# A gated cross-attention and feed-forward block: five sequences of attention ahead of the first up-projection, in place of four, with a new order on every engine

## The edit

Sequence 4 moves ahead of the first `up`. In this beginning, scores are made one sequence ahead instead of two: the projection, the inverse sums and the second norm's transposes get banks of their own, so banks 0 to 3 hold only scores, and the projection of one sequence is issued while the next one's exponentials are due. There is one `probs` tensor for two. Both normalisations move from DVE to ACT (with `-mean * rnorm` from POOL), the first sines and the weight tables from POOL to DVE. Queries and keys are transposed into one 640 columns wide PSUM view and leave it by one copy. For sequences 0 to 4 the widening of the inverse sums by POOL is replaced by 16 small matmuls with a broadcast operand. All splits of W1 move behind the start of `up(0)`. `UNITS_IN` of the team 0 periods becomes that of the later teams. The order of the first loads changes.

```diff
-WARM_UP = 9
+WARM_UP = 7
-UNITS_IN = {4: (0, 5, 5, 1, 1), 5: (1, 3, 0, 1, 0), 6: (1, 3, 0, 1, 0), 7: (1, 3, 0, 1, 0), 8: (1, 3, 0, 1, 0),
-            9: (2, 4, 1, 1, 1), 10: (1, 4, 1, 1, 1), 11: (1, 4, 1, 1, 1), 12: (1, 4, 1, 1, 0),
+UNITS_IN = {5: (2, 4, 1, 2, 0), 6: (1, 4, 1, 2, 0), 7: (1, 4, 1, 2, 0), 8: (1, 4, 1, 1, 0),
+            9: (2, 4, 1, 2, 0), 10: (1, 4, 1, 2, 0), 11: (1, 4, 1, 2, 0), 12: (1, 4, 1, 1, 0),
...
 # ACT
-                nc.scalar.activation(q_t[:, :], ps[:, FRONT, :], ACT.Copy).then_inc(q_copied, 1)
-                act.wait_ge(k_transposed, f + 1)
-                nc.scalar.activation(k_t[:, :], ps[:, key_bank(f), 0:P], ACT.Copy).then_inc(k_copied, 1)
+                nc.scalar.activation(qk_t[:, :], ps_qk_t, ACT.Copy).then_inc(qk_copied, 1)
...
-            for f in range(1, TILES):
+            for f in range(1, TILES + 1):
                 exponentials(f, (0,))
-                copy_inv(f - 1)
-                exponentials(f, (1, 2))
+                if f >= 2:
+                    normalise_x2(f - 2)
+                exponentials(f, (1,))
+                normalise(f + 2)
+                if f < TILES:
+                    copy_qk(f + 1)
+                exponentials(f, (2,))
                 if f >= 2:
                     copy_x2_t(f - 2)
                 exponentials(f, (3,))
-                if f + 2 < TILES:
-                    copy_qk(f + 2)
-                split_w1_hi(f - 1)
+                copy_inv(f)
...
             for i in range(FC):
                 activate(0, i)
                 if i + W0_RING < FC:
                     split_w0_hi(i + W0_RING)
-                if i in (2, 8, 10):
-                    split_w1_hi(TILES + 1 + (2, 8, 10).index(i))
-                if i == EARLY_TRANSPOSE:
-                    copy_qk(TILES)
+                if i == NEXT_TRANSPOSE:
+                    copy_qk(TILES + 1)
+                if i in (1, 2, 4, 7, 9, 11, 12, 13):
+                    split_w1_hi((1, 2, 4, 7, 9, 11, 12, 13).index(i))
 # DVE
             def first_period(f):
-                if f + 1 < TILES:
-                    mask_and_max(f + 1, (0, 1))
-                divide(f - 1)
-                turn_probs(f, (0,))
-                ...
+                mask_and_max(f, (0, 1))
+                if f:
+                    divide(f - 1)
+                mask_and_max(f, (2, 3))
+                turn_probs(f, (0, 1))
+                if f < TILES:
+                    moments(f + 3)
                 turn_probs(f, (2,))
-                add_attention(f - 1)
+                if f:
...
+                    add_attention(f - 1)
+                    sum_x2(f - 1)
+                invert(f)
                 turn_probs(f, (3,))
-                invert(f)
-                sum_x2(f - 1)
-                variance_x2(f - 1)
-                normalise_x2(f - 1)
+                if f:
+                    variance_x2(f - 1)
 # PE
             def transpose_inv_sum(f):
...
                 for n in range(PER_GROUP):
                     cols = slice(n * P, (n + 1) * P)
-                    last = nc.tensor.transpose(ps[:, BACK, cols], inv_wide[:, cols], ident[:, :])
+                    if f > TILES:
+                        last = nc.tensor.transpose(ps[:, inv_bank(f), cols], inv_wide[:, cols], ident[:, :])
+                    else:
+                        for g in range(GROUPS):
+                            h = g * PER_GROUP + n
+                            last = nc.tensor.matmul(ps[g * HD:(g + 1) * HD, inv_bank(f), cols],
+                                                    inv_sum[:, h:h + 1].to_broadcast([P, HD]), ident[:, :],
+                                                    start=True, stop=True)
...
             def first_period(f):
                 if f:
-                    project(f - 1)
+                    pe.wait_ge(divided, f)
+                if f < TILES:
+                    transpose_qk(f + 1)
                 if f >= 2:
                     transpose_x2(f - 2)
-                if f + 2 < TILES:
-                    transpose_qk(f + 2)
-                    keep_warm(1)
-                    scores(f + 2)
-                else:
-                    keep_warm(2)
+                if f:
+                    project(f - 1)
+                if f < TILES:
+                    scores(f + 1)
+                    keep_warm(1 if f else 2)
                 transpose_inv_sum(f)
                 apply_values(f)
...
-            transpose_qk(1)
-            scores(1)
+            keep_warm(4)
             pe.wait_ge(w_out_landed, 16)
-            for f in range(TILES):
+            for f in range(TILES + 1):
                 first_period(f)
-            project(TILES - 1)
-            transpose_x2(TILES - 2)
-            keep_warm(4)
             transpose_x2(TILES - 1)
             up(0)
```

More of the change, by code:

```diff
@@ L225, in value_banks, with project_bank, inv_bank, x2_bank @@
             return ps[:, first:first + BLOCKS, 0:PER_GROUP * BLOCK]
-        def key_bank(f):
-            return FFN if f < TILES else BACK
+        def project_bank(b):
+            return EARLY_PROJECT if b < TILES else BACK
+        def inv_bank(f):
+            return FRONT if f < TILES else BACK
+        def x2_bank(b):
+            bank, first = (EARLY_X2, D // 2) if b < TILES else (FRONT, 0)
+            return ps[:, bank, first:first + D // 2].bitcast(FP16)
         def halves_of(tensor):
@@ L299, in _ @@
             load_keys(2)
+            sp.dma_start(gates[:, 0:1], g_xattn.partition_broadcast(P)).then_inc(gates_landed, 16)
+            sp.dma_start(gates[:, 1:2], g_ffn.partition_broadcast(P)).then_inc(gates_landed, 16)
             load_w0(1)
             load_w0(2)
+            for b in range(TILES, X_RING):
+                load_x(b)
+            load_ctx(TILES)
             for n in range(W1_PARTS // 2):
                 load_w1(n)
+            load_ctx(TILES + 1)
+            load_keys(3)
+            load_ctx(TILES + 2)
             sp.dma_start(bias0[:, :], bias0_in).then_inc(bias_landed, 16)
             sp.dma_start(bias1[:, :], bias1_in.partition_broadcast(P)).then_inc(bias_landed, 16)
-            for b in range(TILES, X_RING):
-                load_x(b)
             for n in range(W1_PARTS // 2, W1_PARTS):
                 load_w1(n)
[L310 to L314, removed]
+            load_keys(4)
+            load_ctx(TILES + 3)
+            load_keys(5)
             load_keys(6)
+            load_keys(7)
             for p in range(RAW_RING, RAW_RING + PAIRS):
                 load_w0(p)
-            load_keys(7)
+            load_keys(8)
+            turn(0)
+            load_keys(9)
             load_w0(PAIRS + RAW_RING)
             load_w0(PAIRS + RAW_RING + 1)
-            turn(0)
-            load_keys(8)
             turn(1)
-            load_keys(9)
             load_keys(10)
@@ L410, in period @@
                 widen(f)
-                if f > TILES:
-                    x2_inverse_root(f - 1)
-                unpack_hidden(team, refills[2:3])
+                x2_inverse_root(f - 1)
                 if up_behind(f) is None and f + 2 < SEQS:
                     inverse_roots(f + 2)
-                unpack_hidden(team, refills[3:])
+                unpack_hidden(team, refills[2:])
             nc.gpsimd.memset(ident[:, :], 0.0).then_inc(const_zeroed, 1)
@@ L429, in _ @@
             pool.wait_ge(const_made, 4)
[L430 to L442, removed]
-            rope(1)
[L444 to L448, removed]
-            for f in range(1, TILES):
-                widen(f)
-                x2_inverse_root(f - 1)
+            for c in range(3):
+                inverse_roots(c)
+            rope(1)
+            for f in range(TILES):
+                rope(f + 2)
+                if f:
+                    x2_inverse_root(f - 1)
+                inverse_roots(f + 3)
+            rope(TILES + 2)
             x2_inverse_root(TILES - 1)
[L453 to L456, removed]
             unpack_hidden(0, range(HIDDEN_RING))
-            for f in range(TILES, SEQS):
+            for f in range(TILES + 1, SEQS):
                 period(f)
@@ L480, in copy_inv @@
                     act.wait_ge(divided, f)
-                nc.scalar.activation(inv_sum_t[:, :], ps[:, BACK, :], ACT.Copy).then_inc(inv_copied, 1)
+                nc.scalar.activation(inv_sum_t[:, :], ps[:, inv_bank(f), :], ACT.Copy).then_inc(inv_copied, 1)
             def exponentials(f, groups):
@@ L485, in exponentials, with normalise_x2 @@
                     act.wait_ge(masked, HEADS * f + h + 1)
-                    row = probs_of(f)[:, h * P:(h + 1) * P]
+                    row = probs[:, h * P:(h + 1) * P]
                     nc.scalar.activation(row, row, ACT.Exp, bias=minus_max[:, f % 2, h:h + 1], scale=-1.0,
                                          accum_out=prob_sum[:, f % 2, h:h + 1]).then_inc(exped, 1)
+            def normalise_x2(b):
+                u = b % 2
+                act.wait_ge(x2_shift_made, b + 1)
```

(106 more changed lines are left out.)

252 lines of the change are left out of this document (106 added, 146 removed).

## The program it belongs to

```python
# x (16, 128, 512), ctx (16, 128, 128); 16 query heads and 4 key heads of 32
q = rms_norm(layernorm(x)) * q_norm_w;  k = rms_norm(ctx) * k_norm_w;  v = ctx
q, k = rope(q), rope(k)                       # q*cos + rotate_half(q)*sin
scores = where(causal, q @ k.T / sqrt(32), -1e30)
x = x + tanh(g_xattn) * (softmax(scores) @ v) @ w_out.T
X = layernorm(x).astype(float16)              # 2048 tokens x 512
D = gelu(X @ W0.T + bias0).astype(float16)    # W0 (2048, 512)
x = x + tanh(g_ffn) * (D @ W1.T + bias1).astype(float16)
```

## Where the time went without the edit

| | |
|---|---|
| median of three runs | 434.58 us (432.76, 434.58, 434.7) |
| the profiled execution: time, span | 430.71 us, 428.9 us |
| PE busy | 392.3 us (91%) |
| DVE busy | 294.1 us (69%) |
| ACT busy | 202.1 us (47%) |
| POOL busy | 160.1 us (37%) |
| chain that ended last | PE 55%, DVE 15%, ACT 11%, POOL 10%, issue 7% |

### Profiler output for the unedited kernel

How to read it: one execution, slowest core, us unless ns; L and a number is a source line. 1 busy time by engine, 2 the same in 40 slices (tenths; PEclk the granted TensorE clock), 3 DMA queues, 4 the chain that set the end, 5 groups by cost and what they waited for, 6 DMA issues and landing times.

```text
span 428.9 us, 8868 instructions
## 1 busy us (share of the span) xinstructions
PE 392.3 (91%) x3190; PEld 280.3 (65%) x3190; DVE 294.1 (69%) x1069; ACT 202.1 (47%) x677; POOL 160.1 (37%) x186
## 2 busy tenths in 40 slices
PE   8468866999999889989999999999999999999996
PEld 3244433478776555668877667678866766788884
DVE  5877745688978777979845886799747584562112
ACT  1625666276665547633373663733385361333000
POOL 5472111161946466515213745607024621010330
PEclk9758967999999999999999999999999999999999
DMA  6993000214204120133500132133610000220001
GB/s 194 290 385 131 18 21 6 98 61 150 98 2 139 50 72 2 42 90 110 169 29 18 57 116 71 57 117 99 199 51 2 27 25 26 75 98 2 24 24 49
DMA packets 33467, 35.28 MB, mean 82 GB/s; under 512 B 3216, under 2 KB 26896, under 8 KB 33296
## 3 DMA queue, kind: packets, MB, share of 16 engines
q1 hardware_dynamic: 32704, 34.62, 25.0%
q10 hardware_dynamic: 720, 0.10, 0.1%
HBM read 30.52 MB, written 4.19 MB: 81 GB/s over the span
## 4 chain that ended last, share of the span: by engine, by line
PE 55%; DVE 15%; ACT 11%; POOL 10%; issue 7%; DMA 1%; ACTq 0%; POOLq 0%; DVEq 0%
PE ps L928 22%; PE ps L951 13%; ACT probs_even L487 7%; PE ps L898 7%; PE ps L891 6%; POOL qk_sin L364 4%; DVE probs_t L632 2%; POOL qk_roped L376 2%; POOL qk_roped L372 2%; PE ps L875 2%; PE ps L863 2%; DVE w_lo L691 2%; DVE probs_even L622 1%; DVE w_lo L676 1%; DVE x_normed L670 1%
## 5 line engine op out<-in xcount | busy, mean ns | idle before, releaser
L951 PE MATMUL ps<-w_hi,hidden 128*128 128x512 f32 x256 | 108.2, 423 | 0.4 <-issue 0.4
L928 PE MATMUL ps<-x_t,w_hi 128*128 128x512 f32 x256 | 100.5, 392 | 1.4 <-ACT x_t L493 1.4
L951 PE MATMUL ps<-w_lo,hidden 128*128 128x512 f32 x256 | 100.2, 391 | 0.0
L928 PE MATMUL ps<-x_t,w_lo 128*128 128x512 f32 x256 | 99.7, 390 | 0.0
L487 ACT ACTIVATE probs_even<-probs_even,minus_max 128x128 f32<-128x128 f32 x224 | 86.6, 389 | 18.1 <-DVE minus_max L622 18.1
L401 POOL CAST hidden<-hidden 128x512 fp32r<-128x512 f16 x64 | 44.9, 714 | 91.8 <-ACT hidden L501 56.3
L501 ACT ACTIVATE hidden<-ps,bias 128x512 f16<-128x512 f32 x64 | 44.0, 688 | 70.4 <-PE ps L928 70.4
L898 PE MATMUL ps<-w_out,mixed_t 128*128 128x512 f32 x128 | 62.6, 635 | 3.1 <-DVE mixed_t L643 3.1
L951 PEld LDWEIGHTS ps<-w_hi,hidden 128*128 128x128 f32 x256 | 48.4, 189 | 15.7 <-issue 6.0
L676 DVE TENSOR_TENSOR w_lo<-w_raw,w_hi 128x512 fp32r<-128x512 f32 x64 | 53.2, 833 | 6.1 <-ACT w_hi L516 4.4
L928 PEld LDWEIGHTS ps<-x_t,w_hi 128*128 128x128 f32 x256 | 48.0, 188 | 12.5 <-ACT x_t L493 1.7
(11 more groups left out here) (70 smaller groups left out, 458.2 us busy)
## 6 DMA issues: line engine op xcount, KB each, us to landing
w_raw<-in_w_t SPq DMA_DIRECT2D x40, 512.0 KB, 4.0
x_ring<-in_x SPq DMA_DIRECT2D x16, 256.0 KB, 2.8
out<-x_ring SPq DMA_DIRECT2D x16, 256.0 KB, 2.0
ctx_ring<-in_ctx SPq DMA_DIRECT2D x16, 64.0 KB, 2.5
w_out<-in_w_out_t SPq DMA_DIRECT2D x1, 1024.0 KB, 10.7
keys_ring<-in_ctx SPq DMA_DIRECT2D x16, 64.0 KB, 2.0
keys_ring<-in_ctx SPq DMA_DIRECT2D x16, 48.0 KB, 1.8
keys_ring<-in_ctx SPq DMA_DIRECT2D x16, 32.0 KB, 2.2
```

The source lines that it names most:

```text
L928: last = nc.tensor.matmul(ps[:, FFN + f % 2, :], half[:, f % W0_RING, k, :], x_t[:, k, :], start=(k == 0 and half is w0_hi), stop=(k == KC ...
L951: last = nc.tensor.matmul(ps[:, FFN + t % 2, :], hidden[:, c % HIDDEN_RING, f % CHUNK, :], half[:, f * D:(f + 1) * D], start=(f == 0 and h ...
```

## Expected

PE was taken as nearly full from up(0) on, with ACT setting the pace of the beginning. 5 + 4 + 4 us, less a little, gave 13 us off 434.6, so 421.5 us, between 413 and 430 us.

## On the chip

The edit saved 5.3% of the run time.

The changed kernel takes 409.9 us (median of four runs, 409.22 to 410.37) against 433.67 us of the kernel before (429.6 to 434.7, four runs). The ratio is 0.9467, with a 95% interval of 0.9402 to 0.9533: 23 to 24 us faster. The two profiled executions differ by 20.3 us (430.71 and 410.37 us; spans 428.9 and 408.6 us).

A forecast was written before the change was run, and what follows sets the result against it.

The forecast's parts named there:

- the four terms of the forecast, 5, 4, 4 and 0 to -1 us: Earlier up(0) 5 us, sequence 4's work leaving the full part 4, even down units 4, W1 splits in up(0) 0 to 1 lost.
- up(0) starts at about 79 us, 5 us earlier.: Beginning: first exponentials at about 15 us, then five sequences of 12 to 12.5 us, put up(0) 5 us earlier.
- The old cost of 13.75 us a sequence: Beginning of the kernel before: a sequence's cost, read from projections starting at 60.39 and 74.14 us.
- That ACT would set the pace: Beginning: exponentials 6.3 us, copies and norms 3, inverse sums' wait and copy about 2.5: 12 us; PE's loop about 11.
- Of sequence 4's work, about 4 us leave the full part.: Behind up(0): of sequence 4's about 8 us dense on PE, the projection stays behind and 4 us leave.
- The even spread gives team 0 the density of the later teams: about 4 us.: Team 0's down units behind up(0): even spread removes gaps, 2.4 us in 140 to 160 us against 0.2 later; about 4 us.
- 0 to 1 us lost, as all W1 splits now fall in up(0).: In up(0): with all W1 splits there, ACT gets some 27 us of work for about 29 us; 0 to 1 us lost.
- The strongest way to the other side: half clock, PE's loop of 16 us.: Beginning at half clock: PE's loop 16 us, up(0) at 96 us holding the W1 splits, 439 us; chance of slower 0.07.

## Afterwards

### Why the prediction was right in direction and too small in size

The forecast was 421.5 us, between 413 and 430 us; the kernel took 409.9 us, below the range. The direction and the places were right, the sizes were not.

**The main cause.** Three steps brought the 5.3%. With the new orders but only four sequences ahead, the kernel took 0.978 of the time before (419.73 against 429.49 us on one chip). With the fifth sequence ahead, but the down units behind `up(0)` still in uneven portions of 12, 5, 5 and 10, the ratio was 0.963 (414.5 us on the same chip). With even portions of 9, 8, 8 and 7 it is 0.947 (409.9 us). So the new orders gave 2.2%, the fifth sequence 1.5% and the even spread 1.6%, each with an uncertainty of about 1%. The new orders made the beginning shorter. The fifth sequence lies in what was, with four, a tail of 10.5 us between the last division and `up(0)` in which ACT and DVE had little to do (4.5 and 3.7 us); it put the first `up` step off by 2.0 us only (74.73 to 76.77 us). It and the even spread made the down stage behind 14.8 us shorter in the traces (77.17 to 62.39 us), of which some 6 us, an estimate, are the lower clock (0.92) of the one execution with four ahead. Four sequences ahead with an even spread were not tried. With some 14.5 us a period for the chain, as before, five periods would take about 72 us however the units lie, so little should come of it; this is an estimate.

In the traces the four terms of the forecast, 5, 4, 4 and 0 to -1 us, came to 7.1, 3.6, 7.0 and +1.2 us; with 1.4 us elsewhere that is 20.3 us, against the 13 us that were forecast.

**"up(0) starts at about 79 us, 5 us earlier."** It started at 76.77 us, 7.1 us earlier. The forecast let the first exponentials start at 15 us, as before, and gave a sequence 12 to 12.5 us, which makes 75 to 77.5 us and not 79; what the rest was for is not said. The first exponentials came at 17.93 us, 2.9 us later than before, and from there `up(0)` was 58.8 us away, 11.8 us a sequence, with 11.0 us in the middle ones. So the time of a sequence was put too long, and the late start hid a part of that. The old cost of 13.75 us a sequence, from which the forecast started, was too long as well: it is the longest of three distances between projections, 12.7 us in the mean. That ACT would set the pace, with the projection beside the exponentials, was right for the two middle periods: from 40 to 61 us the chain of waits has, for each sequence, the exponentials, copies, norms and the wait for the inverse sums, and no projection. Around the first and the last projection (32.65 to 37.20 and 65.91 to 70.96 us) it is still in the chain. What was not seen is a second reason why the old order was slow: the transposes of the second norm's result were queued behind the projection, and ACT's copy of them stood ahead of the last four exponentials of the next sequence. Swapping those two calls in the kernel before gave 0.7% (0.9932, 0.9882 to 0.9983); in the trace `up(0)` started 5.0 us earlier, 1.5 us of it by a first projection that ran faster ahead of any swapped call (3.70 for 5.40 us). ACT waited in program order: it had the inputs of its next exponentials and stood 3.3 us, from 48.67 to 51.98 us, for a copy that came ahead of them. The Trainium skill's page "TensorE: Matmul & The Clock Gate", in the paragraph "Engine queue depths" of its section "Architectural detail: the array is 16× 32×32, not 1× 128×128", calls the queues of ACT and DVE strict FIFO, and this wait of ACT agrees. The clock had a part too: from 20 to 76 us it was 0.93 in the mean, and 0.74 before. How much of the 7.1 us is the clock's was not separated; the four projections together took 17.3 us in place of 19.4 us.

**"Of sequence 4's work, about 4 us leave the full part."** Right: transposes, scores, inverse sums and values of one sequence take 3.6 us from start to start where PE is dense in the kernel before (0.47, 1.10, 0.59 and 1.43 us).

**"The even spread gives team 0 the density of the later teams: about 4 us."** This is the step that failed most. The mechanism was right, the size was 7 us: team 0's down stage shrank by 10.55 us (72.94 to 62.39 us), and 3.6 of them are the work. The 4 us rested on one 20 us stretch with 2.4 us of idle time against 0.2 us; carried over a stage of 73 us that difference alone is nearly 8 us. The two whole stages stood in the same trace: with the same 32 units, 72.94 us for team 0 and 62.62 us for the next one, 10.3 us for the work and the density together, where the forecast had 8. Over the whole stage PE was idle 5.9 of 72.94 us, against 1.1 of 62.62 us one team later, and matmuls' busy times overlap, so that a gap is longer than its idle time. Counted from start to start, attention in the periods of sequences 5 to 8 cost about 9 us each beside its 5 down units, and about 7.5 us each one team later. That the chain itself did not get shorter was shown: the changed kernel with 12, 5, 5 and 10 units in place of 9, 8, 8 and 7 took 414.5 us (ratio 0.9627), with a period of 5 units of 16.3 us (135.07 to 151.38 us), and its stage took 67.11 us instead of 62.39 us. These 4.7 us, 1.7 of them idle time and 3.0 longer matmuls at a clock of 0.95, do not make up the 7 us; where the others come from is not shown. With four sequences ahead and the units of before, the new orders left PE 7.5 us idle in this stage, more than the 5.9 us of the old ones: they closed none of its gaps.

**"0 to 1 us lost, as all W1 splits now fall in up(0)."** This term was wrong in sign: nothing was lost. ACT was busy 26.5 of 31.08 us, as reckoned, and PE had no idle time at all; the stage was 1.2 us shorter than before, 0.8 us of it idle time that `up(0)` had before.

**The strongest way to the other side: half clock, PE's loop of 16 us.** It did not happen. From 20 to 76 us the granted clock was 0.93 on average, and of the four projections two took 3.65 us, the others 4.75 and 5.24 us. Without the matmuls that only fill PE's waits the changed kernel took 411.37 us (ratio 0.9478, 0.9399 to 0.9556), and with a clock of 0.79 over the same stretch `up(0)` started 2.0 us later in its trace, so even there the pace nearly held.

**What the sum had no term for.** Some 3 us of the measured difference are in no pair of stages. The executions of the kernel before differ, and the longer ones show a lower clock: on one chip one took 428.48 us at a mean clock of 0.968 and another 432.78 us at 0.959. The profiled one, from which the rows were read, took 430.71 us, below the median of 433.67 us; this is the luck of one execution, not a work of the change. The changed kernel's four runs lie at 0.981 to 0.985 and within 1.2 us. The trace shows the two levels where a stretch lies wholly in one (0.50 and 1.00 from 60 to 80 us in steps of 2 us). The same page of the Trainium skill, in its section "What's actually happening", names two states, 1.2 and 2.4 GHz, and the trace agrees; the values between are means over a stretch that holds both. That the 3 us come from this was not tested; two more filling matmuls in each of two periods of the kernel before gave 0.9956, with an interval that reaches 1.0004.

**What stays open.** How the 9.2 us by which `up(0)` starts earlier with the new orders and four sequences (83.90 to 74.73 us) divide further. The one swap, tried in the kernel before, gave about 3.5 us in its trace. Leaving the widening of the inverse sums to POOL in the changed kernel, behind the rotary products, cost 4.5 us by the medians (414.4 us, ratio 0.9638), of which 1.6 us showed ahead of `up(0)` in its trace; 1.8 us showed in `up(0)`, at a clock of 0.94, but the kernel with uneven units had the same there with nothing changed ahead of it. The norms' move to ACT, the single copy of queries and keys and the load order were not tried alone, and what the higher clock of the beginning gave was not separated.

### What to carry to other kernels

Look for the stretch ahead of a dense phase in which one result runs alone through engine after engine; a further piece of independent work put there can cost far less than its own length (2.0 us for 11 here), and it lightens the dense phase by all it did. In the dense phase give each step enough filling to cover the latency of the chain beside it, evenly: a chain of 14.5 us with 5 us of filling and 7.5 us of its own work on PE leaves gaps, however full its neighbours are. When such a gap is to be sized, compare the whole stage with the stage that it is to become, from start to start (here 72.94 and 62.62 us in one trace), and measure a pace over every sequence, not over one pair.

### What the runs showed of the hardware

In a stage that is otherwise full, waits of 1.7 to 1.8 us went with a lower granted clock: team 0's down stage had 0.92 on average with four sequences ahead and 0.95 with uneven units, and 1.00 in the changed kernel, where no wait was over 0.8 us. With uneven units the clock was 0.50 from 140 to 142 us and from 156 to 158 us, each time a few microseconds behind such a wait. Just behind one of them the value matmuls took 1.89 us in place of 1.34 us, behind the other 1.39 us. So a gap can cost more than its length: there, 1.7 us more idle time went with 3.0 us more busy time. It is no rule: in the changed kernel PE waited 1.7 us ahead of 72.67 us, and `up(0)` ran at 1.00 from 76.77 us on; the stage of the kernel before, with waits of 0.7 us at most, had 1.00 in its profiled execution, and that of the same program with more filling ahead of `up(0)` fell to 0.72 from 154 to 160 us, behind waits of 1.0 us at most.

ACT needs longer for the norm than DVE did: 0.80 us for 128x512 with scale and bias (803 ns mean, five instructions) against 0.55 us on DVE. But what the move adds to ACT is not this difference, it is the whole of both norms: about 1.7 us of the 11.0 us of a middle sequence (0.70, 0.70 and 0.29 us from start to start, the last for the keys), on the engine that sets the pace there. Whether it paid was not tried alone.
